# A graph attention layer on one core: adjacency loads of 2 MB in 16 KB runs, four held, in place of 1 MB in 8 KB runs, six held

### Which function is being tuned?

```python
h = jnp.maximum(_layernorm(x, axis=-1), 0.0)             # x: 8192 x 256 float32
support = (h @ weight).reshape(-1, H, D).transpose(1, 0, 2)   # H = 4, D = 64
f1 = jnp.einsum('hnd,hd->hn', support, weight_u[..., 0])[:, None, :]
f2 = jnp.einsum('hnd,hd->hn', support, weight_v[..., 0])[:, :, None]
masked = leaky_relu(f1 + f2, 0.2) * adj                  # 4 x 8192 x 8192
mask = masked != 0
attn = softmax of masked over the columns where mask holds, else 0
out = jnp.einsum('hnm,hmd->hnd', attn, support)
out = out.transpose(1, 0, 2).reshape(-1, H * D) + bias + h @ proj_w.T + proj_b
return x + out
```

### What was edited?

A tile's adjacency comes in two loads of 2 MB, each a run of 16384 bytes for a partition, in place of four of 1 MB with runs of 8192 bytes. Four such buffers are held (8 MB, two tiles) in place of six (6 MB, one and a half). TensorE packs the same matmuls in the same order in total, with one wait and one release for eight of them in place of four; in the first stage they stand behind the second and fourth tile of a round in place of behind each. The memory comes from buffers with a second life: the features' transposes `hT` lie in `onehot`, which the second stage writes, and `spare`, `uv_row`, `projb_row` and `place_hi` lie in the last tiles of `base`, which are written late in the first stage.

```diff
--- before.py
+++ after.py
@@ -18,8 +18,8 @@
 BLOCKS = OWN + 1
 BITS = 8
 LOAD = 4
-UNITS = 4
-HELD = 6
+UNITS = 2
+HELD = 4
 GS = 2
 ALONE = 4
 RING = 3
@@ -93,7 +93,6 @@
         record = sb("record", [P, TILES, REC])
         seg_top = sb("seg_top", [P, CANDS // 8])
         spilled = sb("spilled", [P, TILES], BF16)
-        spare = sb("spare", [P, 4, HF])
 
         WIDE = RING * GS * BLOCKS * ROW
         att = sb("att", [P, WIDE])
@@ -105,7 +104,11 @@
         SN = 2 * 2 * LOAD * ROW
         stage = att[:, 2 * XN:2 * XN + SN].rearrange("p (b h i c) -> p b h i c", b=2, h=2, i=LOAD)
         assert 2 * XN + SN <= WIDE
-        uv_tmp = spare[:].rearrange("p (q c) d -> p q c d", q=2)
+
+        uv_tmp = base[:, TILES - 4:].rearrange("p (q c) d -> p q c d", q=2)
+        uv_row = base[:, TILES - 6:TILES - 4]
+        projb_row = base[:, TILES - 7]
+        place_hi = base[0:2, TILES - 9:TILES - 7].rearrange("p a d -> p (a d)").bitcast(BF16)
 
         ident = sb("ident", [P, P])
         ones_f = sb("ones_f", [P, 1])
@@ -113,14 +116,11 @@
         before = sb("before", [P, P], BF16)
         minus_mid = sb("minus_mid", [P, P], BF16)
         w_all = sb("w_all", [P, KC, 2, ROW])
-        uv_row = sb("uv_row", [P, 2, HF])
         bias_row = sb("bias_row", [P, HF])
-        projb_row = sb("projb_row", [P, HF])
         eps_col = sb("eps_col", [P, 1])
         pack_w = sb("pack_w", [P, BITS, P], BF16)
         ones_row = sb("ones_row", [2, P], BF16)
         place = sb("place", [2, WORDS], BF16)
-        place_hi = sb("place_hi", [2, WORDS], BF16)
         bit_mask = sb("bit_mask", [P, BITS], I32)
         bit_code = sb("bit_code", [P, BITS], I32)
         bit_ramp = sb("bit_ramp", [P, BITS], I32)
@@ -130,7 +130,6 @@
         slot_no = sb("slot_no", [P, SPILL])
         row_no = sb("row_no", [P, P])
 
-        hT = sb("hT", [P, 2, KC * P])
         stats = sb("stats", [P, LOAD, 6])
         mean_var = sb("mean_var", [P, LOAD, 2])
         std = sb("std", [P, LOAD])
@@ -151,6 +150,7 @@
         reach = sb("reach", [P, GS])
         distance = sb("distance", [P, GS, P])
         onehot = sb("onehot", [P, 2, GS, P])
+        hT = onehot[:].rearrange("p a b m -> p a (b m)")
         onehotT = sb("onehotT", [P, RING, GS, P])
         edge_rec = sb("edge_rec", [P, 2, GS, SENT])
         edge_slot = sb("edge_slot", [P, GS])
@@ -274,7 +274,7 @@
         dn_adjf = att[:, 0:P]
         dn_diag, dn_s, dn_zero, dn_e, dn_eT = (
             att[:, P + q * H * P:P + (q + 1) * H * P].rearrange("p (h m) -> p h m", h=H) for q in range(5))
-        dn_out, dn_x, dn_xhat, dn_base = (spare[:, q, :] for q in range(4))
+        dn_out, dn_x, dn_xhat, dn_base = (base[:, q, :] for q in range(4))
         dn_rest = att[:, P + 5 * H * P:]
         dn_acc = dn_rest[:, 0:HF]
         dn_sup = dn_rest[:, HF:2 * HF]
@@ -321,7 +321,7 @@
             for dst, src in ((uv_row[:, 0, :], weight_u.rearrange("h d o -> o (h d)")),
                              (uv_row[:, 1, :], weight_v.rearrange("h d o -> o (h d)")),
                              (bias_row[:, :], bias),
-                             (projb_row[:, :], proj_b.rearrange("(o d) -> o d", o=1))):
+                             (projb_row, proj_b.rearrange("(o d) -> o d", o=1))):
                 sp.dma_start(dst, src.to_broadcast([P, HF])).then_inc(s_w_in, 16)
             for c in range(KC):
                 sp.dma_start(w_all[:, c, 0, 0:HF], proj_wT[c * P:(c + 1) * P, :]).then_inc(s_w_in, 16)
@@ -418,8 +418,8 @@
                         project(LOAD * g + q - 1)
                     if q == 1:
                         pack_places(g + 1)
-                    if q > 0:
-                        pack_unit(g + 1, q - 1)
+                    if q > 0 and q % UNITS == 0:
+                        pack_unit(g + 1, q // UNITS - 1)
 
             def offsets(g):
                 first, size = groups[g]
@@ -668,7 +668,7 @@
             const(pool.iota(record[:, :, R_ROW], [[0, TILES]], base=1, channel_multiplier=1, **ramp))
             const(pool.memset(att[:, 2 * XN + SN:], 0.0))
             pool.wait_ge(s_w_in, 16 * W_LOADS)
-            const(pool.tensor_tensor(bias_row[:], bias_row[:], projb_row[:], ALU.add))
+            const(pool.tensor_tensor(bias_row[:], bias_row[:], projb_row, ALU.add))
             assert const.n == POOL_CONSTS
             pool.wait_ge(s_pool_const, POOL_CONSTS)
```

### Where does the old version spend its time?

The page is one execution under the profiler, slowest core; times in us unless marked ns, Lnnn a source line. Parts: engine busy times, 40 slices in busy tenths (PEclk is TensorE's granted clock), DMA queues, the critical chain, the costliest instruction groups (busy, mean ns, idle before and its releaser), DMA issues.

```text
span 882.8 us, 11231 instructions
## 1 busy us (share of the span) xinstructions
PE 699.6 (79%) x3015; PEld 433.5 (49%) x3015; DVE 649.6 (74%) x2781; ACT 128.5 (15%) x478; POOL 527.3 (60%) x598
## 2 busy tenths in 40 slices
PE   3989999999855877878777687878788887697755
PEld 0656666666423444544544454444454544354443
DVE  4557666756525887979788797877979787797963
ACT  0223333323210101000011000000100010100100
POOL 4444455455475676676666767666676676666450
PEclk9999999999956999989999997999979799997966
DMA  8999999999997999999999999999999999999920
GB/s 318 421 410 396 417 419 417 409 411 419 424 401 270 358 401 380 379 407 379 400 378 382 399 378 405 377 387 369 386 408 381 400 377 401 387 378 406 409 80 21
DMA packets 63856, 329.83 MB, mean 374 GB/s; under 512 B 12795, under 2 KB 15560, under 8 KB 31024
## 3 DMA queue, kind: packets, MB, share of 16 engines
q1 hardware_dynamic: 43056, 286.28, 80.9%
q0 software_dynamic: 18432, 34.30, 10.8%
q10 hardware_dynamic: 2304, 8.52, 2.4%
HBM read 328.99 MB, written 16.91 MB: 392 GB/s over the span
## 4 chain that ended last, share of the span: by engine, by line
DVE 48%; PE 31%; issue 8%; another core or an unknown queue 5%; DMA 4%; POOL 2%; ACT 1%; SPq 0%; POOLq 0%; ACTq 0%
DVE att L898 11%; PE ps_words L400 8%; DVE cand L754 7%; PE ps_agg L381 6%; PE ps_two L381 6%; DVE base L908 5%; PE ps_agg L461 4%; DVE codes_rest L779 2%; PE ps_two L400 1%; DMA att<-in_x 1%; DVE cand_rest L759 1%; DVE record L778 1%; DVE onehot L824 1%; DMA adj_raw<-in_adj 1%
## 5 line engine op out<-in xcount | busy, mean ns | idle before, releaser
L690 POOL DMA_INDIRECT att<-support_table,idx x384 | 415.2, 1081 | 214.4 <-issue 105.7
L461 PE MATMUL ps_agg<-att,ident 128*128 128x260 f32 x640 | 187.1, 448 | 57.1 <-DVE att L898 57.0
L461 PEld LDWEIGHTS ps_agg<-att,ident 128*128 128x128 f32 x640 | 137.4, 223 | 93.8 <-issue 70.0
L400 PE MATMUL ps_words<-adj_raw,pack_w 128*128 128x512 fp8e4 x640 | 173.6, 408 | 5.8 <-DMA adj_raw<-in_adj 5.8
L754 DVE MAX8 cand<-ps_words 128x8 f32<-128x128 f32 x320 | 67.2, 283 | 58.9 <-PE ps_words L400 58.9
L898 DVE TENSOR_TENSOR att<-att 128x1536 f32<-128x1536 f32 x64 | 109.5, 1750 | 0.6 <-ACT att L605 0.6
L400 PEld LDWEIGHTS ps_words<-adj_raw,pack_w 128*128 128x128 bf16 x640 | 60.9, 103 | 95.5 <-issue 30.3
L400 PE MATMUL ps_two<-adj_raw,pack_w 128*128 128x512 fp8e4 x384 | 102.5, 412 | 4.4 <-DMA adj_raw<-in_adj 3.0
L681 POOL COPY record<-att 128x8 f32<-128x8 f32 x64 | 13.6, 213 | 116.8 <-ACT att L547 116.8
L381 PE MATMUL ps_agg<-w_all,hT 128*128 128x260 f32 x256 | 63.0, 389 | 4.1 <-ACT hT L543 4.1
L400 PEld LDWEIGHTS ps_two<-adj_raw,pack_w 128*128 128x128 bf16 x384 | 36.6, 105 | 59.9 <-issue 19.1
(11 more groups left out here) (118 smaller groups left out, 801.9 us busy)
## 6 DMA issues: line engine op xcount, KB each, us to landing
adj_raw<-in_adj SPq DMA_DIRECT2D x256, 1024.0 KB
support_table<-att ACTq DMA_DIRECT2D x16, 520.0 KB, 8.6
att<-in_x SPq DMA_DIRECT2D x16, 512.0 KB, 6.5
out<-base SPq DMA_DIRECT2D x15, 512.0 KB
att<-support_table,idx POOLq DMA_INDIRECT x384
out<-base SPq DMA_DIRECT2D x4, 128.0 KB
w_all<-in_proj_wT SPq DMA_DIRECT2D x2, 128.0 KB, 5.6
w_all<-in_weight SPq DMA_DIRECT2D x2, 128.0 KB, 5.9
```

The lines of the kernel that those rows point to most:

```text
L400: mm = nc.tensor.matmul(ps_words[buffer_of(t)][:, k * 512:(k + 1) * 512], pack_w[:, u * UT + s, :], adj_low[:, n % HELD, s, k * 512:(k + 1 ...
L461: mm = nc.tensor.matmul(ps_agg[:, b, 0:ROW], ident[:] if k < OWN else onehotT[:, g % RING, b], gathered[:, g % RING, b, k], start=(k == 0) ...
L690: pool.indirect_dma_start(gathered[:, g % RING, b, k, :], None, table, bass.IndirectOffsetOnAxis(idx[:, g % RING, b, k:k + 1], 0), bounds_ ...
```

### What were the times without the change?

| what | value |
|---|---|
| time, median of 3 (lowest, highest) | 884.42 us (882.22, 884.61) |
| the profiled execution's own time, and its span | 884.53 us, 882.8 us |
| busy: PE, DVE, POOL, ACT | 79%, 74%, 60%, 15% of the span |
| chain that ended last: DVE, PE, issue, unknown, DMA | 48%, 31%, 8%, 5%, 4% |
| hardware queue q1 (loads of adjacency and x, output): packets, MB, share of 16 engines | 43056, 286.28, 80.9% |
| software queue q0 (the gathers) | 18432, 34.30, 10.8% |
| hardware queue q10 (16 stores of the table) | 2304, 8.52, 2.4% |
| adjacency loads | 256 of 1024 KB |
| first slice, slice 13 and the last two of 40, moved bytes | 318, 270, 80 and 21 GB/s |

### What was predicted before the run?

The prediction took TensorE to bound the projection stage and a loop of VectorE and TensorE the attention stage. To 884.4 us it added 3 us for slower stores and gathers, less 1 us of waits: 886.4 us, range 877 to 894.

### Faster or slower?

Slower: a run takes 7.2% more time than it did.

| | before | after |
|---|---|---|
| time, median (lowest to highest), 10 runs each | 883.86 us (881.79 to 886.92) | 947.27 us (943.18 to 952.47) |
| ratio | | 1.0721, 95% interval 1.0691 to 1.0751 |
| span of the profiled execution | 882.8 us | 945.4 us |
| hardware queue q1: packets, share of 16 engines | 43056, 80.9% | 24624, 74.5% |
| chain that ended last: waits for gathered rows (DMA att<-support_table,idx) | not among the rows of the page | 11% |

The account below looks back on a forecast made before the run.

Parts of the forecast that it names:

- Later gathers have most of a group's time in hand.: Attention stage, gathers after the first: claimed to have time to spare, so no time was added for them.
- the last table store: Store of 7.62 us on the chain: nine packets an engine, each behind an adjacency packet, growing by up to 2.9 us.
- the first gathers: First gathers of neighbour rows, 6.21 us on the chain: may grow by an amount like the last table store's.
- A much slower kernel, near 900 us: Attention stage: gathers late in every group would bring near 900 us; no chance of its own, slower in all 0.34.
- the bottleneck of the first stage: Projection stage: TensorE, busy 127.45 of 130 us, sets the pace, and its order of matmuls stays.
- what two tiles held ahead are worth: Waits for adjacency and rows: cheaper bytes and two tiles held in place of one and a half save perhaps 1 us.
- The even beat: Attention stage: the same VectorE product returning after 37.92 and 37.93 us, read as a loop of VectorE and TensorE.
- a limit in bytes: Attention stage: a real bandwidth limit behind DMA share 1.00; 2% off roughly 530 us gives about 874 us; faster 0.22.

### Why was the prediction wrong?

The prediction was 886.4 us, at most 894; the kernel took 947.27 us, 7.2% more.

**The main cause: adjacency in runs of 16 KB makes the gathers late in the attention stage.** With the changed kernel's 2 MB loads, 8 MB held, aliased buffers and order of work all kept, and only its runs cut to 8 KB, the time was 877.71 us, against 947.27 us with 16 KB; the kernel before, measured beside it, took 881.87 us. The changed kernel's trace shows VectorE waiting eleven times for gathered rows, 56.8 us (once, 11.1 us, before), and a pair of groups (four output tiles) taking 42.55 us in place of 37.9; about 14 pairs of that give the difference.

**Why the run's length matters to the gathers.** Gathers and adjacency share the 16 DMA engines, and their queues start packets by turns. Each gather has three packets for each engine, so a group's twelve have 36. If each waits for one run of adjacency, they need 36 x 0.33 + 3 = 15 us with 8 KB and 36 x 0.64 + 3 = 26 us with 16 KB; GpSimd issues them in 16 us, and a group has 19 us. The trace shows 29.4 us from the first issue to the last landing with 16 KB. The turns can be counted: from 642 to 664 us, with gathers pending all the time, 545 packets started on the gathers' queue and 558 on the adjacency's, where it was 655 and 1039 before the change. With half the gathers, 18 turns, 16 KB and 8 KB came out alike, 0.937 and 0.939 of the kernel before. Runs of 4 KB brought the gathers in no sooner than 8 KB did (19.8 and 20.1 us from the first issue to the last packet's start in the first group, against 27.3 us with 16 KB), since their issuing then set the pace. The Trainium skill, in "DMA: Bandwidth & Descriptors", section "Queues, rings and completion order", says that an engine round-robins between its queue rows and switches only at packet boundaries; by that rule, the packet counts agree.

**The step that failed: "Later gathers have most of a group's time in hand."** The prediction let packets of other transfers wait behind one adjacency packet each, 0.65 us for a run of 16 KB. It counted this for the last table store and the first gathers, and put it at nothing for the gathers of all later groups. There it adds 36 turns x 0.31 us more = 11 us, on a group of 19 us. The prediction read the absence of waits for rows before the change as ample slack. The slack could have been counted from the same page: 15 us of turns against 19 us a group, 4 us in hand. The trace before agrees: the last packet of a group's gathers started 4 to 7 us before VectorE took up the rows. After the change one group of each pair had its last packet 12 to 13 us after the last issue in place of about 6, and that group took about 23 us in place of 19. The other group of the pair was spared: VectorE and TensorE had stood still, the four buffers were full, no adjacency started for 8.1 us (665.6 to 673.7 us in one pair), and the gathers passed. So the cost was 4.6 us a pair, and not the 7 us in every group that the turns asked for beyond the slack. A much slower kernel, near 900 us, was to take "gathers that come late in every group". They came late in every second one, and that cost about four times the 16 us that the sentence allowed.

**Too low, and made good later: the first gathers.** The sum took 3 us for the last store and the first gathers. The first group's last gather took 13.6 us from its issue to VectorE's use of the rows in place of 6.2, well over the 2.9 us more that were allowed. But the kernel made most of it good: at the third group it was only 1.1 us behind. The loss came after that, where the prediction had put nothing.

**Right: the bottleneck of the first stage.** TensorE was expected to set its pace, and it is busy 127.45 of 130 us between 70 and 200 us before and after; packets of twice the length bought nothing there.

**Right in direction: the stores.** The table stores' median time to landing went from 8.6 to 10.1 us where up to 2.9 us more was estimated for the last. With half the gathers left out the last one, on the chain, took 10.31 us in place of 7.62.

**Too low: what two tiles held ahead are worth.** The prediction had 1 us. With runs of 8 KB the rest of the change gains 0.5% (ratio 0.9954, interval 0.9932 to 0.9976), about 4 us. Which part of it does so, the 8 MB held or TensorE's longer pieces, was not isolated.

**The even beat was read too simply.** 37.9 us for each pair looked like a loop of VectorE and TensorE alone, with the memory side free. That held for what ended most waits, but not for how near the next wait was: the gathers were 4 us from being it. The prediction read the chain before as free of adjacency loads, which is not quite so: it holds one load in the attention stage, 10.81 us at 400.76 us. The DMA share of 0.98 to 1.00 in the attention stage was the warning. The rival built on it, a limit in bytes that fewer packets would lift to 874 us, did not happen. With half the gathers left out the stretch from 300 to 700 us moved 402 GB/s with runs of 16 KB and 400 GB/s with 8 KB, where it had been 389 GB/s before, and fewer packets gained nothing.

### What carries over to other kernels?

Where a bulk stream and small latency-bound transfers share the DMA engines, size the bulk's contiguous run by the small ones: count their packets for each engine in a period, multiply by the time of one bulk run, and compare with the period. Of the three lengths tried 8 KB was best; 16 KB lost 7.7% and 4 KB lost 1.8% against it. Larger loads and deeper buffers can be had without longer runs, by laying the two halves of a partition's data apart in SBUF (877.71 us). And the absence of a wait is not slack: before a change that slows a transfer, work out when that wait would begin.

### What did the runs show of the hardware?

- Two queues that both have packets waiting started them one for one, though the gathers' packets are of 4 to 4160 bytes and the adjacency's mostly of 16 KB: 545 against 558 packets in 22 us beside runs of 16 KB, and 837 against 840 in 60 us where such a run took 1.19 us.
- A load onto 64 partitions moves about half as fast as one onto 128: 236 against 414 GB/s, with the DMA share at 1.01 and 1.00, so a full share doesn't mean full speed. These loads went to the lower and the upper 64 partitions in turn. The Trainium skill, in "SBUF — State Buffer", section "Door 1: The DMA port swizzle", says that the rate depends on how many of 16 ports the partitions reach, and that partitions 64 and up switch to the other port of each pair; each of these loads then reaches half of them, and the halved rate agrees.
- A run of 4 KB costs more by the byte than one of 8 KB: 26 us of all 16 engines over 36864 more packets, by estimate 26 x 16 / 36864 = 11 ns a packet. From 8 KB to 16 KB it was 712 - 704 = 8 us over 18432 packets (0.812 x 877.0 and 0.745 x 945.4), 7 ns, and the time gained nothing by it, even where the gathers were in time.
- A single gather of 128 rows takes 48 packets in each of these kernels (18432 for 384, 9216 for 192), and beside a busy stream its three turns an engine are what it costs.
